# A fused cross-attention and feed-forward kernel: V products, weight halves and batch 1's context moved in the attention; operands, end of the first pass and a W block reordered in the feed-forward

**Profiler page.** One profiled execution on the slowest core, in us unless ns is written; L12 is line 12 of the kernel. 1 busy time (PEld: TensorE's weight loads), 2 busy tenths in 40 slices (PEclk: granted clock), 3 DMA queues, 4 the chain that ended last, 5 costly groups with the idle time before them and its releaser, 6 DMA issues.

```text
span 2210.4 us, 28475 instructions
## 1 busy us (share of the span) xinstructions
PE 2175.2 (98%) x10208; PEld 1015.6 (46%) x10208; DVE 1526.1 (69%) x2705; ACT 903.4 (41%) x1589; POOL 970.9 (44%) x715
## 2 busy tenths in 40 slices
PE   5999999999999999999999999999999999999999
PEld 2444444444444444454444444444444444444444
DVE  6888888888888888885545454554575656565653
ACT  5666777677767777662111111111351111111110
POOL 2112222222122212165544444454587867777776
PEclk8999999999999999999999999999999999999999
DMA  5677778887787777758777776767748676676763
GB/s 172 156 177 175 173 181 187 183 179 174 179 181 182 177 177 170 173 160 248 176 209 188 198 195 196 203 187 202 212 153 238 172 214 177 209 190 203 192 197 100
DMA packets 625100, 409.77 MB, mean 185 GB/s; under 512 B 524864, under 2 KB 542272, under 8 KB 624832
## 3 DMA queue, kind: packets, MB, share of 16 engines
q1 hardware_dynamic: 620352, 391.18, 69.0%
q10 hardware_dynamic: 4608, 16.78, 2.9%
HBM read 181.41 MB, written 100.66 MB: 128 GB/s over the span
## 4 chain that ended last, share of the span: by engine, by line
PE 92%; DVE 2%; issue 2%; ACT 2%; DMA 0%; POOL 0%; ACTq 0%; POOLq 0%; DVEq 0%
PE ps_s L921 21%; PE ps_e L921 14%; PE ps_e L1453 10%; PE ps_e L1455 10%; PE ps_e L1454 10%; PE ps_g L1455 5%; PE ps_g L1454 5%; PE ps_g L1453 5%; PE ps_g L921 3%; PE ps_s L1455 2%; PE ps_s L1454 2%; PE ps_s L1453 2%; DVE uc L421 1%; ACT wc L1295 0%; DMA xr<-in_L_ffn_W 0%
## 5 line engine op out<-in xcount | busy, mean ns | idle before, releaser
L1231 POOL TENSOR_TENSOR xr<-xr,run 128x512 f32<-128x512 f32 x256 | 354.4, 1395 | 313.2 <-DVE run L1387 233.7
L545 POOL TENSOR_TENSOR ul<-u,uh 128x512 f16<-128x512 f32 x128 | 157.7, 1235 | 615.0 <-ACT uh L610 509.6
L1453 PE MATMUL ps_e<-wc,uc 128*128 128x512 f16 x1024 | 388.1, 379 | 2.1 <-DVE wc L429 1.5
L1455 PE MATMUL ps_e<-wc,uc 128*128 128x512 f16 x1024 | 388.1, 379 | 0.0
L1454 PE MATMUL ps_e<-wc,uc 128*128 128x512 f16 x1024 | 388.1, 379 | 0.0
L1326 ACT ACTIVATE un<-u32n 128x512 f16<-128x512 f32 x192 | 115.5, 626 | 504.1 <-DVE u32n L439 215.7
L921 PE MATMUL ps_s<-pt,vh 128*128 128x512 f16 x1024 | 306.4, 381 | 4.5 <-issue 4.5
L1376 DVE TENSOR_TENSOR un<-u32n,un 128x512 f16<-128x512 f32 x192 | 247.6, 1307 | 40.2 <-ACT un L1326 35.8
L629 ACT ACTIVATE pf<-ps_e,nbias,e_scale 128x512 f32<-128x512 f32 x256 | 198.6, 776 | 136.4 <-DVE nbias L768 136.0
L1401 DVE SCALAR_TENSOR_TENSOR xr<-ps_e,a_ffn,xr 128x512 f32<-128x512 f32 x64 | 48.0, 751 | 281.3 <-PE ps_e L1455 264.6
L785 DVE SCALAR_TENSOR_TENSOR pn<-pf,rinv,pn 128x512 f16<-128x512 f32 x256 | 181.0, 748 | 58.9 <-ACT pn L639 54.9
(11 more groups left out here) (155 smaller groups left out, 3640.1 us busy)
## 6 DMA issues: line engine op xcount, KB each, us to landing
xb<-in_x SPq DMA_DIRECT2D x64, 512.0 KB, 5.4
x_scratch<-xb SPq DMA_DIRECT2D x64, 512.0 KB, 4.4
u32n<-x_scratch SPq DMA_DIRECT2D x32, 1024.0 KB, 7.1
xr<-x_scratch SPq DMA_DIRECT2D x64, 512.0 KB, 6.5
acc_scratch<-xr SPq DMA_DIRECT2D x64, 512.0 KB, 5.7
xr<-acc_scratch SPq DMA_DIRECT2D x64, 512.0 KB, 6.9
out<-xr SPq DMA_DIRECT2D x63, 512.0 KB, 4.4
wscan<-in_L_ffn_W ACTq DMA_DIRECT2D x32, 512.0 KB, 4.1
```

The lines of the kernel that those rows point to most:

```text
L545: nc.gpsimd.tensor_tensor(ul[:, ct, cols], u32[:, ct, :], uh[:, ct, cols], ALU.subtract).then_inc(s_ul, 1)
L1231: nc.gpsimd.tensor_tensor(o, o, run[:, h, :], ALU.add).then_inc(s_add, 1)
L1453: nc.tensor.matmul(bank[:, :], hi, wh, start=k == 0, stop=False)
L1455: ins = nc.tensor.matmul(bank[:, :], lo, wh, start=False, stop=k == HK - 1)
```

**Old kernel.**

- time, median of 3 (lowest to highest): 2209.43 us (2209.09 to 2210.88)
- the profiled execution: 2212.39 us, span 2210.4 us
- mean granted clock of TensorE: 0.994
- TensorE matmul (PE): 2175.2 us, 98% of the span
- VectorE (DVE): 1526.1 us, 69%
- GpSimd (POOL): 970.9 us, 44%
- ScalarE (ACT): 903.4 us, 41%
- the chain that ended last: PE 92%, DVE 2%, issue 2%, ACT 2%

**Reference program.**

```python
def xattn(pcd_up, pcd_down):                    # Wq, Wk, Wv, Wskip: 256 x 256
    q = einsum('oc,bcn->bon', Wq, pcd_up)
    k = einsum('oc,bcm->bom', Wk, pcd_down)
    v = einsum('oc,bcm->bom', Wv, pcd_down)
    attention = softmax(einsum('bcn,bcm->bnm', q, k) / sqrt(256), axis=-1)
    return einsum('oc,bcn->bon', Wskip, pcd_up) + einsum('bnm,bcm->bcn', attention, v)

def ffn(x):                                     # W: 2048 x 2048, lora_A: 8 x 16 x 2048, lora_B: 8 x 2048 x 16
    h = einsum('bsd,nrd->nbsr', x, lora_A)
    lora_out = einsum('nbsr,nor->bso', h, lora_B * (2.0 * lora_weights)[:, None, None])
    return einsum('bsd,od->bso', x, W) + bias + lora_out

x = x + tanh(g_xattn) * xattn(layernorm(x), ctx)
x = x + tanh(g_ffn) * ffn(layernorm(x))
```

**Modification.** In the attention, the first batch's two V products and the writing of their halves move from steps 0 and 1 to step 2; ScalarE makes all four first pieces of u ahead of the high halves of the second and third weights; VectorE writes those weights' low halves and the scaled skip weight behind the row maxima of step 0, where before they stood ahead of the loop; and batch 1's context work (maximum, scale, halves, products) runs one step later than before. In the feed-forward, the halves of job 0's first four operands are written between the last pieces of the attention and quad 1's rest, where before they were written behind quads 2 and 3 (the others move from quads 5 and 6 to 3 and 4), with GpSimd's sums ahead of them; the transposing DMAs of the first operands are issued ahead of W pair 3; the last job of the first pass takes its products in the order of the very last job, with other PSUM banks; and of the second pass's W pair 5 the blocks are loaded in another order, the last one on a semaphore of its own, for which only the last unit of quad 10 waits.

```diff
@@ -106,6 +106,7 @@
...
         s_wq_in = [sem("s_wq_in0"), sem("s_wq_in1")]
+        s_w_late = sem("s_w_late")
         s_stats2 = sem("s_stats2")
@@ -114,12 +115,12 @@
...
-        def load_w_part(eng, n, blk):
+        def load_w_part(eng, n, blk, done=None):
             p, h, kk = n // 4, n // 2 % 2, n % 2
...
             eng.dma_start(w_in[:, n % 2, blk, :, :], w[o0:o0 + CH, d0:d0 + 256].rearrange("(t p) d -> p t d", p=P)
-                          ).then_inc(s_wq_in[n % 2], 16)
+                          ).then_inc(s_wq_in[n % 2] if done is None else done, 16)
@@ -272,6 +273,18 @@
...
+            def later(b):
+
+                return 1 if b == 0 else 0
+
+            def gv_of_step(g):
+
+                b, m = divmod(g, STEPS)
+                if g == STEPS:
+                    return 1, 3
+                n = m - 4 - later(b)
+                return (b + 1, n) if n >= 0 and b + 1 < B else (None, None)
+
@@ -325,13 +338,17 @@
...
-                if job == JOBS - 1 and i >= 5:
+                if job % B == B - 1 and i >= 5:
                     return EV * job + {6: 11 + h, 5: 13 + h}[i]
...
-                return (0, 1, 2, 3, 4, 6, 5) if job == JOBS - 1 else range(NP)
+                return (0, 1, 2, 3, 4, 6, 5) if job % B == B - 1 else range(NP)
+
+            def bank_of(job, i):
+
+                return "abcdacb"[i] if job % B == B - 1 else BANK[i]
@@ -438,6 +455,11 @@
...
+
+            def row_low(dve, job, i):
+                dve.wait_ge(s_uhi, NP * job + LO_ORDER.index(i) + 1)
+                nc.vector.tensor_tensor(un[:, SLOT[i], 1, :], operand(i), un[:, SLOT[i], 0, :],
+                                        ALU.subtract).then_inc(s_ulo, 1)
@@ -566,7 +588,7 @@
...
                         u_low(to, i)
-                    if m == 0 and b + 1 < B:
+                    if m == later(b) and b + 1 < B:
                         ctx_max(b + 1)
@@ -650,26 +672,26 @@
...
                 gv_high(0, 1)
-                u_make(0, 0)
-                u_make(0, 1)
+                for i in range(4):
+                    u_make(0, i)
                 act.wait_ge(s_wsc, 8)
...
                     w_high(i)
-                u_make(0, 2)
-                u_make(0, 3)
                 load_piece(0)
...
                     exp_tile(g, 1)
-                    if g < 2:
-                        gv_high(0, 2 + g)
-                    if b + 1 < B and m >= 4:
-                        gv_high(b + 1, m - 4)
+                    if g == 2:
+                        gv_high(0, 2)
+                        gv_high(0, 3)
+                    of, k = gv_of_step(g)
+                    if of is not None:
+                        gv_high(of, k)
                     p_high(g, 0)
                     p_high(g, 1)
-                    if b + 1 < B and m == 2:
+                    if b + 1 < B and m == 2 + later(b):
                         ctx_high(b + 1)
@@ -727,6 +749,8 @@
...
+
+                def skip_scaled(b):
                     dve.wait_ge(s_com, 4 * b + 3)
@@ -848,8 +872,6 @@
...
                 dve.wait_ge(s_wsc, 8)
-                for i in (1, 2):
-                    w_low(i)
                 nc.vector.tensor_scalar(c_exp[:, :], wpow[:, 0:1], 2.0 ** (-4 - U_EXP - GV_EXP - 2 * IN_EXP),
@@ -859,7 +881,6 @@
...
                 dve.wait_ge(s_wsc, 12)
-                dve.wait_ge(s_wtl, 3)
                 sum_scale(0)
@@ -869,6 +890,11 @@
...
                         row_bias(g, t)
+                    if g == 0:
+                        for i in (1, 2):
+                            w_low(i)
+                        dve.wait_ge(s_wtl, 3)
+                        skip_scaled(0)
                     if g >= LAG + 1:
@@ -878,23 +904,26 @@
...
                     row_scale(g)
-                    if g < 2:
-                        gv_low(0, 2 + g)
-                    if b + 1 < B and m >= 4:
-                        gv_low(b + 1, m - 4)
+                    if g == 2:
+                        gv_low(0, 2)
+                        gv_low(0, 3)
+                    of, k = gv_of_step(g)
+                    if of is not None:
+                        gv_low(of, k)
                     if b == B - 1 and 1 <= m <= 4:
...
                     if b + 1 < B:
-                        if m == 0:
+                        if m == 0 + later(b):
                             ctx_absmax(b + 1)
-                        if m == 1:
+                        if m == 1 + later(b):
                             ctx_scale(b + 1)
-                        if m == 2:
+                        if m == 2 + later(b):
                             ctx_low(b + 1)
-                        if m == 3:
+                        if m == 3 + later(b):
                             sum_scale(b + 1)
+                            skip_scaled(b + 1)
                         if m == 4:
@@ -1009,15 +1038,17 @@
...
                     energy(g)
-                    if g < 2:
+                    if g == 2:
                         pe.wait_ge(s_wtl, 3)
-                        pe.wait_ge(s_gv, 1 + g)
-                        g_or_v(0, 2 + g)
+                        for k in (2, 3):
+                            pe.wait_ge(s_gv, k - 1)
+                            g_or_v(0, k)
                     if g >= LAG:
                         sum_piece(g - LAG)
-                    if b + 1 < B and 3 <= m <= 6:
-                        pe.wait_ge(s_gv, 4 * (b + 1) + (m - 3) - 1)
-                        g_or_v(b + 1, m - 3)
+                    if b + 1 < B and 3 <= m - later(b) <= 6:
+                        k = m - later(b) - 3
+                        pe.wait_ge(s_gv, 4 * (b + 1) + k - 1)
+                        g_or_v(b + 1, k)
                     if b == B - 1 and m < 4:
@@ -1072,9 +1103,14 @@
...
                 normalise(dve, 0)
-                for n in range(NG - 2, NG):
-                    add_piece(dve, n)
-                    sum_stats(dve, n)
+                add_piece(dve, NG - 2)
+                sum_stats(dve, NG - 2)
+                row_low(dve, 0, 0)
+                row_low(dve, 0, 1)
+                add_piece(dve, NG - 1)
+                sum_stats(dve, NG - 1)
+                row_low(dve, 0, 3)
+                row_low(dve, 0, 2)
@@ -1124,9 +1160,9 @@
...
                 def load_w_again():
-                    for at in AREAS:
-                        sp.wait_ge(s_stored[1][2 * at[0] + at[1]], 16 * (B // 2))
-                        load_w_part(sp, 5, 2 * at[0] + at[1])
+                    for blk in (0, 3, 2, 1):
+                        sp.wait_ge(s_stored[1][blk], 16 * (B // 2))
+                        load_w_part(sp, 5, blk, s_w_late if blk == 1 else None)
                     for n in (6, 7):
@@ -1137,13 +1173,14 @@
...
-                for n in (2, 3):
-                    sp.wait_ge(s_unit, 8 * (n - 1))
-                    load_w_pair(sp, n)
+                sp.wait_ge(s_unit, 8)
+                load_w_pair(sp, 2)
                 for q in range(NQ):
...
                 turn_x(0)
+                sp.wait_ge(s_unit, 16)
+                load_w_pair(sp, 3)
                 turn_y(0)
@@ -1153,7 +1190,7 @@
...
                     if job > 0:
-                        store(job - 1, AREAS[3])
+                        store(job - 1, AREAS[2 if job == B else 3])
                     if job == B:
@@ -1172,7 +1209,7 @@
...
                     if job + 1 < JOBS:
-                        store(job, AREAS[2])
+                        store(job, AREAS[3 if job == B - 1 else 2])
                 store(JOBS - 1, AREAS[3])
@@ -1243,13 +1280,12 @@
...
                         t_low(q, n)
-                    if q == 1:
+                    if q == 0:
                         first_sums(0)
+                        second_sum(0)
+                        last_sum(0)
                     if q == 2:
                         rstd2_of(B - 1)
-                        second_sum(0)
-                    if q == 3:
-                        last_sum(0)
                 for job in range(B):
@@ -1302,9 +1338,11 @@
...
-                def w_quad(q):
+                def w_first(q):
                     w_copy(q)
...
+
+                def w_rest(q):
                     b_high(q, 5, 2, 3)
@@ -1332,21 +1370,27 @@
...
-                AT = {2: (0, 1), 3: (3, 2), 5: (4, 6), 6: (5,)}
+                AT = {3: (4, 6), 4: (5,)}
                 act.wait_ge(s_fsc, 8)
...
                     for q in range(8 * p, 8 * p + 8):
-                        if q == 2:
-                            for i in range(2):
-                                act.wait_ge(s_pt[i], 8 * NG)
                         if q == HK:
...
                                 act.wait_ge(s_x1_stored[i], 16 * B)
-                        w_quad(q)
+                        if q == 1:
+                            w_first(q)
+                            for i in range(2):
+                                act.wait_ge(s_pt[i], 8 * NG)
+                            for i in (0, 1, 3, 2):
```

(30 more changed lines are left out.)

**Effect.** Run time stayed within half a per cent, down by 0.22%.

| | before | after |
|---|---|---|
| median (lowest to highest), 14 runs each, taken side by side | 2210.93 us (2208.3 to 2213.45) | 2205.51 us (2204.57 to 2209.0) |
| ratio, 95% interval | | 0.9978 (0.9970 to 0.9985), 3.3 to 6.6 us faster |
| the profiled execution | 2212.39 us, span 2210.4 us | 2205.88 us, span 2203.9 us |
| TensorE busy | 2175.2 us | 2173.1 us |
| VectorE, ScalarE, GpSimd busy | 1526.1, 903.4, 970.9 us | 1522.2, 902.8, 972.0 us |

The account below looks back on a forecast made before the run. TensorE is busy for 98% of the span, so the change could win only where TensorE waits. Minus 1, minus 3 and minus 3.7 us sum to minus 7.7 us, about 2202 us, predicted between 2196 and 2207.5 us.

Parts of the forecast that it names:

- minus 1 us in the attention's start: Wait before the first V times probabilities: step 1's probabilities about 1 us earlier, the gap and its low clock staying.
- minus 3 in the feed-forward's first pass: TensorE's waits for VectorE's low halves of W: two operand low halves, 3.09 us, move into VectorE's idle time.
- minus 3.7 at the second pass: Second pass's start: the 2.02 us wait for the last W blocks and about 1.7 us of low clock both go.
- The side that was called likelier: Whole kernel: faster by over 0.2%, chance 0.77, against 0.19 for within 0.2% and 0.04 for slower.
- the two sides of this sum: Softmax chain, attention's start: V halves and context maximum leave; the weights' low halves, 1.41 us, come in.
- The strongest way in which the forecast could fail: First pass: moved transposing DMAs hold up quad 4's W, VectorE runs dry, the 3 us and more lost; about 2211 us.

**Why the prediction held in its direction and range, and where its steps missed.**

The forecast was 2202 us, from three terms: minus 1 us in the attention's start, minus 3 in the feed-forward's first pass, minus 3.7 at the second pass. Measured were 2205.51 us against 2210.93, a ratio of 0.9978 (0.9970 to 0.9985), so about 4.9 us where 7.7 were forecast. The direction and the range (2196 to 2207.5) held. The side that was called likelier, faster by over 0.2%, came out at 0.22%, with the 0.2% inside the interval. The forecast also started from 2209.43 us, the median of three runs, where the fourteen taken side by side gave 2210.93. In the traces one term was too large by a third (2.42 for 3.7 us), one a little too small and in part right by luck (3.66 for 3), and the third cannot be found in the time.

**The main cause of the gain: the operands' halves left the first pass.** The forecast said that VectorE sets the pace of the quads there, and that two low halves, 3.09 us, would go into time in which it stood idle, for minus 3 us. With only these edits made to the kernel before, the stage from the feed-forward's first unit to the second pass took 638.42 us instead of 642.07, and the kernel 2208.29 us against 2212.31. That is 3.65 of the 6.08 us that the two stages of the feed-forward gained in the traces. The first 3.0 of them stand at the first product; a wait of 0.48 us behind it went too. Before the change VectorE stood 2.41 us for TensorE's last attention piece; the lines are of the kernel before:

```profile
954.59 0.69 DVE L389 BATCH_NORM_STATS2 stats<-xb 128x6 f32<-128x512 f32 x1
957.69 0.75 DVE L382 SCALAR_TENSOR_TENSOR xb<-ps_s,a_sum,xb 128x512 f32<-128x512 f32 x1 [2.41 <-PE ps_s L921]
```

and in the changed kernel the first two halves, 2.02 us from 954.76, stand in that hole, of which 0.47 us are left. So 1.94 us of idle time were filled, not 3.09. The larger part is one that the forecast had not counted: the halves got shorter, 9.97 us for all seven before, 7.35 after (2.02, 1.17, 0.68, 2.05 and 1.43). VectorE's other waits came to the same, one of its small instructions took 0.93 us longer, and its first sum of quad 7 came 3.7 us sooner. That the term of 3 us was nearly met is in part luck. The long writes ran beside GpSimd, as these two of the kernel before:

```profile
979.02 1.72 POOL L1216 TENSOR_TENSOR u32n<-u32n 128x512 f32<-128x512 f32 x1
...
979.54 1.75 DVE L1376 TENSOR_TENSOR un<-u32n,un 128x512 f16<-128x512 f32 x1
```

while one with GpSimd idle took 0.68 us (the second of the group of two at 976.41 us of the changed kernel; it began at 977.78, and GpSimd stood from 977.31 to 979.86). The Trainium skill, "SBUF — State Buffer", section "Who interferes with whom", states that a VectorE instruction with two SBUF inputs contends with a GpSimd instruction that reads SBUF; these rows agree with it, 1.75 against 0.68 us. Either side can pay: the write at 959.74 us of the changed kernel took 0.68 us too, and the GpSimd instruction that began 0.09 us behind it took 1.61 us, where the same one took 1.16 us elsewhere. No kernel was run that separates the filled idle time from the shorter writes; the shares are read from the traces.

**The W block: the wait went, and 1.5 us of the gain were given back.** The forecast took the wait of 2.02 us for the last W blocks and 1.7 us of low clock behind it as gone for good, minus 3.7 us. Up to quad 11 that is what came: 3.93 us, with the granted clock at 1.00 in the 4.40 us behind quad 10's start (1586.4 to 1590.8 us of the changed kernel) where it had been 0.61. But the first product of the pass needs the last quads' halves, and those come from a chain that is slower than TensorE. The step that failed is that a wait for one thing was priced by its length, without asking what would end last once it was gone. In each quad the work passes four times between ScalarE and VectorE, each waiting for the other's result. In the changed kernel (ScalarE and VectorE; groups in order of time):

```profile
1602.04 0.67 ACT L1325 ACTIVATE uc<-ps_e,fscale 128x512 f32<-128x512 f32 x1
...
1602.61 1.26 ACT L1331 ACTIVATE wc<-ps_e,fscale 128x512 f16<-128x512 f32 x2
...
1603.32 0.75 DVE L438 SCALAR_TENSOR_TENSOR uc<-ps_e,fscale,uc 128x512 f32<-128x512 f32 x1 [1.20 <-ACT wc L1331]
...
1603.99 0.74 DVE L446 SCALAR_TENSOR_TENSOR wc<-ps_e,fscale,wc 128x512 f16<-128x512 f32 x1
...
1604.65 1.40 DVE L438 SCALAR_TENSOR_TENSOR uc<-ps_e,fscale,uc 128x512 f32<-128x512 f32 x2
...
1605.42 0.63 ACT L1338 ACTIVATE wc<-uc 128x512 f16<-128x512 f32 x1 [0.69 <-DVE uc L438]
1605.96 0.67 ACT L1331 ACTIVATE wc<-ps_e,fscale 128x512 f16<-128x512 f32 x1
1605.96 0.74 DVE L446 SCALAR_TENSOR_TENSOR wc<-ps_e,fscale,wc 128x512 f16<-128x512 f32 x1
...
1606.66 0.75 DVE L438 SCALAR_TENSOR_TENSOR uc<-ps_e,fscale,uc 128x512 f32<-128x512 f32 x1
...
1607.44 0.63 ACT L1338 ACTIVATE wc<-uc 128x512 f16<-128x512 f32 x1 [0.30 <-DVE uc L438]
...
1607.98 0.67 ACT L1325 ACTIVATE uc<-ps_g,fscale 128x512 f32<-128x512 f32 x1
```

Each engine waits in turn (1.20, 0.69, 0.30 us), so neither looks full, and yet the turn takes 5.94 us (1607.98 minus 1602.04) where TensorE needs 5.19 for a quad at full clock. The two quads of lead that TensorE has are used up by quad 13, and then it waits 0.63 and 0.47 us and pays the rest in shorter stops. So the first product came 44.04 us behind the first unit of the pass, 2.42 us sooner than before (46.46), and not 3.93. With the W block's edits alone it was 44.05. What paces it was settled by two kernels in which VectorE wrote only 8 of 512 columns of one low half in each quad of this pass. Where that half lies beside the chain (factor 5, VectorE's write at 1605.96 above), 44.04 us stayed; where it lies between two sums on the chain (factor 0, the write at 1603.99), it was 41.78 us, close to TensorE's own 41.5 (8 times 5.19), and all its waits there were gone. The same chain stands in the first pass, where a quad without operands' halves took 5.95 us: that VectorE alone sets the pace there was half of it.

**The attention's start: a small early gain that is not seen in the time.** The forecast was that the probabilities of step 1 would come 1 us earlier, for minus 1 us. With only the attention's edits the kernel took 2211.22 us against 2212.31 (ratio 0.9998, 0.9988 to 1.0007), which shows no gain and would not show one of 1 us. Between the kernel before and the changed kernel the traces show none either: the first V times probabilities began at 49.13 and 49.14 us. But eight traces are there, three with the old attention code, four with the changed one (the changed kernel, the attention's edits alone, and the two with a narrower half) and one with the weights' halves put back. Times are us behind TensorE's first energy product, the steps are counted on from 0 through the batches, and the clock is the one granted from 3.0 to 4.5 us behind that product:

| attention code | step 0's reciprocal | first V times probabilities | clock | row maxima of step 10 |
|---|---|---|---|---|
| before | 7.56, 7.56, 7.56 | 22.58, 22.78, 22.46 | 0.75, 0.93, 0.73 | 75.63, 75.74, 75.71 |
| changed | 8.64, 8.17, 7.85, 7.65 | 22.45, 22.10, 21.75, 21.37 | 0.50, 0.59, 0.80, 0.94 | 75.21, 76.11, 75.32, 74.79 |
| changed, weights' halves back | 7.56 | 21.24 | 0.57 | 73.61 |

The context's maximum, 1.21 us, left VectorE's line between step 0 and step 1: from one reciprocal to the next it took 6.42 us before and 5.19 after. The weights' halves and the scaled skip weight, 1.40 and 0.48 us, came in ahead of step 0's reciprocal and made it 0.1 to 1.1 us later. How much depended on TensorE's clock. In the code before, VectorE was busy with other work until the energies of step 0's second tile were there; in the changed code it waits for them, as in these lines of the changed kernel and of the one with the attention's edits alone:

```profile
32.03 0.69 DVE L784 TENSOR_REDUCE nmax<-ps_e 128x1 f32<-128x512 f32 x1 [1.55 <-PE ps_e L950]
...
31.44 0.69 DVE L774 TENSOR_REDUCE nmax<-ps_e 128x1 f32<-128x512 f32 x1 [1.07 <-PE ps_e L940]
```

So the moves won 0.2 to 1.2 us at the first V times probabilities, 0.7 in the mean, and the profiled execution of the changed kernel is the one with the least. At step 10 the changed code stands between 0.9 us ahead and 0.4 behind, and at the end of the attention nothing can be told. With the weights' halves back at their old place both points came soonest of all, but that is one execution, and its attention took 938.05 us, as in the kernel before. The V halves had hardly cost anything: in the kernel before and the changed one step 1's reciprocal began at 40.5 us, and its scaled high half at 40.97 and 40.92. The forecast had named the two sides of this sum and then put a gain of 1 us on it without adding them up, and booked a gain at this wait as a gain of the whole time.

The traces' two feed-forward stages give 3.66 + 2.42 = 6.08 us, inside the 3.3 to 6.6 us of the timed runs. The profiled span fell by 6.5; the 0.4 beyond is the attention, whose length differed by up to 2.2 us between executions of the same attention code. In the stretch from 49.1 to 56.0 us the clock was granted at 0.76 in the changed kernel and at 0.63 before, behind a gap of the same 4.5 us, but at 0.62 in the kernel that has the same attention code and a narrower half in the second pass: it is no effect of the change.

The strongest way in which the forecast could fail was that the transposing DMAs, now ahead of a W load, would hold up quad 4's W. TensorE waited 0.18 us for it in the changed kernel, and with the edits of the first operands alone the trace lists no such wait.

**What to carry to other kernels.**

Before a vanished wait is booked with its whole length, look for the next condition of the same consumer and work out when that one would be met: here a chain of handovers between two engines, each idle for part of every turn, set a floor of 5.94 us for each quad, and 1.5 of 3.9 us went there. Such a floor does not show in busy shares; add up one turn of the chain, from a group to the same group one iteration later, and shorten only what lies in it. When an instruction is moved out of a chain, weigh what is moved in: 1.21 us out and 1.88 in brought 0.2 to 1.2 us at the next wait, by how soon TensorE's clock rose, and nothing that the timed runs could show. And before a gain of about 1 us is read from two traces, look at how far the executions of one code lie apart at the same point.

**What was unexpected on the hardware.**

A write of VectorE cut from 0.74 to 0.22 us in every one of eight quads changed the time to the first product by 0.00 us, and another one of the same cut by 2.26 us. A write of VectorE with two SBUF inputs took 0.68 us beside an idle GpSimd and up to 1.75 us beside a busy one, and in another place the GpSimd instruction paid instead (1.61 for 1.16 us). Executions of the same attention code differed by up to 2.2 us in its length (938.05 to 940.22 us), while the stages behind it repeated to 0.04 us, so single terms of 1 us could be told in the feed-forward and not in the attention. In the attention's start, between 3.0 and 4.5 us behind the first energy, the same code was granted a clock of 0.50 in one execution and 0.94 in another, behind 5.59 and 6.39 us in which TensorE stood; the first V times probabilities came 1.1 us apart.
